# First layer of a GNN and mixture-of-experts kernel: VectorE's two nested loops become one loop over pairs of steps

### What does this kernel compute?

```python
edge_index = jnp.stack([src, dst])
x = x + _L0_gnn_ref(_layernorm(x, axis=-1), L0_gnn_W, L0_gnn_b, edge_index)
x = x + _L0_ffn_ref(_layernorm(x, axis=-1)[None], ...)[0]

# the first layer
xt = jnp.einsum('ni,oi->no', x, W) + b
out = jax.ops.segment_sum(xt[src], tgt, num_segments=num_nodes)
deg = jax.ops.segment_sum(jnp.ones_like(tgt, dtype=x.dtype), tgt, num_segments=num_nodes)
out = out / (deg + 1.0)[:, None]
```

### Which lines change?

VectorE runs one loop over half the steps with two steps in its body, as TensorE and ScalarE do. It reads no numbers per tile any more. The base of the tile's keys and the flag of its first pass come from `step_now`, two slots of two values; GpSimd writes a step's slot in `fetch`, ahead of the indirect DMA that brings the step's edges, from `step_src`, which it fills per tile with a copy and a memset and after each pass with a memset. `fresh` now has one value for each parity of step, and VectorE copies the flag into it at k = 6. `later` is gone. `degrees` multiplies the degree + 1 with the rows' scale ahead of the reciprocal, so that `means` goes away. The address of the PSUM sums is now a constant for each parity.

```diff
@@ -120,7 +120,7 @@
     WSTEP = NE_X * D * HID // P // NT
     WIDE = NE_X * D * HID // P - (NT - 1) * WSTEP
     IP, IS, IHALF = 0, NT, 2 * NT + 1
-    FIN = 9
+    FIN = 8
 
     xpad = nc.dram_tensor("x_pad", ((NT + 2) * P, D), F32, kind="Internal").ap()
     xnext = nc.dram_tensor("x_next", ((NT + 2) * P, D), F32, kind="Internal").ap()
@@ -202,7 +202,8 @@
         low16 = sb("low16", [P, CK], F16, g1)
         acc_y = sb("acc_y", [P, AGW], F32, g1)
         fresh = sb("fresh", [P, 4], F32, g1)
-        later = sb("later", [P, 2], F32, g1)
+        step_now = sb("step_now", [P, 2, 2], F32, g1)
+        step_src = sb("step_src", [P, 2], F32, g1)
         info = sb("info", [1, IHALF + 1], I32, g1)
         latch = sb("latch", [1, 8], I32, g1)
         tiles = sb("tiles", [1, NT], I32, g1)
@@ -645,12 +646,15 @@
                 return (nc.gpsimd.tensor_copy(H[:, ds(tile, 1), :].rearrange("p a n -> p (a n)"), hst[:, :]),
                         nc.gpsimd.tensor_copy(latch[:, 2:3], latch[:, 3:4]))
 
-            def fetch(q):
+            def fetch(q, now=True):
 
                 pool.wait_ge(eb_turned, q + 1)
                 pool.sem_inc(pool_pace, 1)
-                keeps.link(nc.gpsimd.tensor_scalar(row_idx[:, :], row_at[:, :], float(ALLROWS), None, ALU.min),
-                           nc.gpsimd.tensor_copy(latch[:, 3:4], latch[:, 4:5]))
+                ready = [nc.gpsimd.tensor_scalar(row_idx[:, :], row_at[:, :], float(ALLROWS), None, ALU.min),
+                         nc.gpsimd.tensor_copy(latch[:, 3:4], latch[:, 4:5])]
+                if now:
+                    ready.append(nc.gpsimd.tensor_copy(step_now[:, ds(q & 1, 1), :].rearrange("p a n -> p (a n)"), step_src[:, :]))
+                keeps.link(*ready)
                 pool.sem_inc(pool_pace, 1)
                 pool.indirect_dma_start(eb[0:CK, :], None, etab, bass.IndirectOffsetOnAxis(ap=row_idx[:, 0:1], axis=0)).then_inc(erows_in, 16)
 
@@ -659,18 +663,20 @@
             with pool.Fori(0, NT) as u:
                 q0 = steps_before(pool, u)
                 passes = passes_of(pool, u)
+                nc.gpsimd.tensor_copy(step_src[:, 0:1], base_of[:, ds(u, 1)])
+                nc.gpsimd.memset(step_src[:, 1:2], 0.0)
                 nc.gpsimd.tensor_copy(row_at[:, :], jf[:, ds(u, 1)]).then_inc(pool_rows, 1)
                 pool.wait_ge(pool_rows, u + 1)
                 pool.sem_inc(pool_pace, 1)
                 with pool.Fori(0, passes) as p:
                     with keeps.body(q0 + p, 4):
                         fetch(q0 + p)
-                        keeps.link(*keep(q0 + p, u),
+                        keeps.link(*keep(q0 + p, u), nc.gpsimd.memset(step_src[:, 1:2], 1.0),
                                    nc.gpsimd.tensor_scalar(row_at[:, :], row_at[:, :], float(P // GRAIN), None, ALU.add))
                     pool.sem_inc(kept, 1)
             Q = all_steps(pool) * 2
             with keeps.body(Q, 4):
-                fetch(Q)
+                fetch(Q, now=False)
                 keeps.link(*keep(Q))
             pool.sem_inc(kept, 1)
             for n in range(1, 4):
@@ -1383,10 +1389,10 @@
                 return (vec.tensor_scalar(kint[:, :], turned_i, 7, None, ALU.arith_shift_right),
                         vec.tensor_scalar(lowi[:, :], turned_i, P - 1, None, ALU.bitwise_and))
 
-            def make_keys(q, u):
+            def make_keys(q, h):
 
                 v.wait_ge(oh_ready, q * SCN + 1)
-                fin.link(vec.tensor_scalar(keyf[:, :], kint[:, :], base_of[:, ds(u, 1)], float(FAR), ALU.subtract, ALU.min),
+                fin.link(vec.tensor_scalar(keyf[:, :], kint[:, :], step_now[:, h, 0:1], float(FAR), ALU.subtract, ALU.min),
                          vec.tensor_copy(low16[:, :], lowi[:, :]))
                 fin.link(vec.scalar_tensor_tensor(key16[:, :], keyf[:, :], -float(FAR), iota_win[:, :], ALU.max, ALU.subtract))
 
@@ -1401,16 +1407,13 @@
             def add_sums(n, h):
 
                 v.wait_ge(dense_done, n + 1)
-                vec.scalar_tensor_tensor(acc_y[:, :], acc_y[:, :], fresh[:, 0:1], PSF[:, ds(h * 512 + PSY * 512, AGW)],
+                vec.scalar_tensor_tensor(acc_y[:, :], acc_y[:, :], fresh[:, h:h + 1], PSF[:, (h + PSY) * 512:(h + PSY) * 512 + AGW],
                                          ALU.mult, ALU.add).then_inc(added, 1)
                 v.wait_ge(added, n + 2)
 
             def degrees():
-                fin.link(vec.tensor_scalar(dgs[:, 0:1], acc_y[:, D:D + 1], 1.0, None, ALU.add))
-                fin.mark(vec.reciprocal(dgs[:, 1:2], dgs[:, 0:1]))
-
-            def means():
-                fin.link(vec.tensor_scalar(dgs[:, 2:3], dgs[:, 1:2], wsc[:, 3:4], None, ALU.mult))
+                fin.link(vec.tensor_scalar(dgs[:, 0:1], acc_y[:, D:D + 1], 1.0, wsc[:, 2:3], ALU.add, ALU.mult))
+                fin.mark(vec.reciprocal(dgs[:, 2:3], dgs[:, 0:1]))
 
             def add_mean(n):
                 v.wait_ge(x_in, n * 16 + 16)
@@ -1445,10 +1448,8 @@
 
                 if k == 5:
                     degrees()
-                if k == 6:
+                if k == 7:
                     fin.catch()
-                    means()
-                if k == 7:
                     add_mean(n)
                 if k == 9:
                     fin.catch()
@@ -1470,44 +1471,36 @@
             link(*take_run())
             v.sem_inc(keys_taken, 1)
             fin = Chain(v, body_steps)
-            with v.Fori(0, NT) as u:
-                q0 = steps_before(v, u)
-                passes = passes_of(v, u)
-                vec.memset(fresh[:, 2:3], 0.0).then_inc(left_steps, 1)
-                v.wait_ge(left_steps, u + 1)
-                v.sem_inc(dve_go, 1)
-                with v.Fori(0, passes) as p:
-                    q = q0 + p
-                    with fin.body(q, FIN + 5):
-                        make_keys(q, u)
+            half = all_steps(v)
+            with v.Fori(0, half) as i:
+                for h in range(2):
+                    q = i * 2 + h
+                    with fin.body(q, FIN + 4):
+                        make_keys(q, h)
                         for k in range(SCN):
                             one_hots(q, k)
                             if k == 14:
                                 v.wait_ge(eb_turned, q + 3)
                                 fin.mark(*take_run())
+                            if k == 4:
+                                add_sums(q, h)
                             if k == 6:
-                                fin.mark(vec.tensor_copy(fresh[:, 0:2], later[:, :]), vec.memset(fresh[:, 2:3], 1.0))
-                            if k == 4:
-                                add_sums(q, q & 1)
-                                fin.mark(vec.tensor_copy(later[:, :], fresh[:, 1:3]))
+                                v.sem_inc(dve_go, 1)
+                                fin.mark(vec.tensor_copy(fresh[:, h:h + 1], step_now[:, h, 1:2]))
                             ready_node(q, k)
                         fin.catch()
                         v.sem_inc(keys_taken, 1)
-                    v.sem_inc(dve_go, 1)
-            Q = all_steps(v) * 2
+            Q = half * 2
             for n in range(2):
-                with fin.body(Q + n, FIN + 5):
-                    fin.skip(3)
+                with fin.body(Q + n, FIN + 4):
+                    fin.skip(4)
                     add_sums(Q + n, n)
-                    fin.skip(1)
-                    fin.mark(vec.tensor_copy(fresh[:, 0:1], fresh[:, 1:2]))
                     for k in range(5, SCN):
                         ready_node(Q + n, k)
             v.wait_ge(kept, Q + 4)
             v.wait_ge(xstored, Q * 16 + 48)
             v.wait_ge(b1_in, 16)
             steps = Chain(v, left_steps)
-            steps.n = NT
             v.wait_ge(seen, Q + 3)
             steps.link(vec.tensor_reduce(wmax[0:NE_X * HID // P, 2:3], b1_see[:, :], AX.X, ALU.max, apply_absolute_value=True))
 
```

### What does the profiler show before the change?

One profiled execution on the slowest core, in us unless ns is written; L12 is line 12 of the kernel. 1 busy time (PEld: TensorE's weight loads), 2 busy tenths in 40 slices (PEclk: granted clock), 3 DMA queues, 4 the chain that ended last, 5 costly groups with the idle time before them and its releaser, 6 DMA issues. The chain is left out here.

```text
span 2740.9 us, 78368 instructions
## 1 busy us (share of the span) xinstructions
PE 2351.8 (86%) x26231; PEld 1938.8 (71%) x26231; DVE 2207.2 (81%) x7485; ACT 1683.7 (61%) x2363; POOL 1099.5 (40%) x1499
## 2 busy tenths in 40 slices
PE   4678899998899975888888988888888669999999
PEld 3567787777777764777777777777777546666666
DVE  7878888888888866999999998989899875565556
ACT  3545555555555536777777777777777545555554
POOL 1023322222322225777777777777777300000000
PEclk8989999999999996999999999999999889999999
DMA  5300000000000023212121221212121110000000
GB/s 161 125 15 24 24 24 24 24 24 24 24 24 24 24 82 81 36 32 36 32 36 32 36 36 32 36 32 36 32 36 32 50 36 15 15 8 15 15 8 17
DMA packets 112472, 97.63 MB, mean 36 GB/s; under 512 B 41851, under 2 KB 96027, under 8 KB 112315
## 3 DMA queue, kind: packets, MB, share of 16 engines
q1 hardware_dynamic: 83675, 85.14, 10.5%
q0 software_dynamic: 28768, 12.15, 4.8%
HBM read 79.84 MB, written 23.76 MB: 38 GB/s over the span
## 5 line engine op out<-in xcount | busy, mean ns | idle before, releaser
L699 POOL DMA_INDIRECT rows<-att_table,istage x848 | 839.5, 990 | 282.8 <-issue 280.0
L1060 PE MATMUL PS<-M,S 128*128 128x260 f16 x6784 | 791.6, 277 | 158.7 <-DVE M L1618 158.5
L1060 PEld LDWEIGHTS PS<-M,S 128*128 128x128 f16 x6784 | 657.6, 98 | 273.7 <-issue 166.8
L761 ACT CAST C<-PS 128x392 f16<-128x392 f32 x800 | 400.8, 501 | 405.0 <-PE PS L983 405.0
L991 PE MATMUL PS<-XR,C 128*128 128x257 f16 x2499 | 610.2, 279 | 0.0
L992 PE MATMUL PS<-XR,C 128*128 128x256 f16 x2499 | 609.8, 278 | 0.0
L823 ACT ACTIVATE ST<-lob,minus_node 128x1024 f16<-128x1024 f16 x432 | 460.0, 1135 | 4.6 <-DMA lob<-lo_rows 4.6
L828 ACT ACTIVATE ST<-ST 128x4096 f16<-128x4096 f16 x108 | 390.7, 3617 | 0.1
L1396 DVE TENSOR_TENSOR Sl<-iota_two,low 128x512 f16<-128x512 f16 x800 | 353.6, 442 | 32.1 <-DVE shift L1441 7.9
L983 PE MATMUL PS<-OHC,Sl 128*128 128x98 f16 x3200 | 286.6, 212 | 80.0 <-DVE OHC L1398 79.8
L983 PEld LDWEIGHTS PS<-OHC,Sl 128*128 128x128 f16 x3200 | 227.3, 100 | 126.7 <-issue 93.8
(11 more groups left out here) (326 smaller groups left out, 2466.7 us busy)
## 6 DMA issues: line engine op xcount, KB each, us to landing
lob<-lo_rows SPq DMA_DIRECT2D x108, 256.0 KB
rows<-att_table,istage POOLq DMA_INDIRECT x848
xin<-x_pad SPq DMA_DIRECT2D x50, 128.0 KB
x_next<-xnew SPq DMA_DIRECT2D x50, 128.0 KB, 1.7
XR<-x_next SPq DMA_DIRECT2D x7, 896.0 KB, 11.2
x_pad<-in_x_dram SPq DMA_DIRECT2D x1, 6250.0 KB
out_dram<-XR SPq DMA_DIRECT2D x12, 512.0 KB
W_see<-in_L_ffn_W_dram SPq DMA_DIRECT2D x100, 56.0 KB
```

The costliest lines, as they stand in the source:

```text
L699: pool.indirect_dma_start(rows[:, h, k, :], None, atable, bass.IndirectOffsetOnAxis(ap=istage[:, h * BC + k:h * BC + k + 1], axis=0)).then ...
L761: nc.scalar.copy(C[:, h, :, k * CPS * WN:(k + 1) * CPS * WN].rearrange("p a (w r) -> p w a r", r=WN), PS[:, k % 2, 0:CPS * KW].rearrange(" ...
L1060: last = nc.tensor.matmul(PS[:, j, 0:HIV], S[:, h, r, j * P:(j + 1) * P], M[:, h, r, part * HIV:(part + 1) * HIV], start=False, stop=False ...
```

### What were the times without the change?

| | before |
|---|---|
| median of 3 runs | 2749.38 us |
| the profiled execution, own time | 2742.74 us |
| its span | 2740.9 us |
| TensorE busy | 2351.8 us, 86% |
| VectorE busy | 2207.2 us, 81% |
| ScalarE busy | 1683.7 us, 61% |
| GpSimd busy | 1099.5 us, 40% |
| mean granted TensorE clock | 0.956 |

### Faster or slower?

Run time went down by 4.3%.

The changed kernel took 2630.89 us (median of 4 runs, 2627.97 to 2634.61), the kernel before 2750.61 us (4 runs, 2748.79 to 2752.52). The ratio, taken over the runs, is 0.9572, with a 95% interval of 0.9561 to 0.9584; by the two medians alone it would be 0.9565. The forecast was 2636.0 us. The profiled execution took 2627.97 us with a span of 2626.2 us, 114.7 less than before.

The account below looks back on a forecast made before the run. VectorE's gap between steps, which TensorE waits for, was taken as the bound. 48 boundaries give 110.9 us, the 49th 0.49, the last step 0.49, the start 1.5: 113.4 off 2749.4 gives 2636.0 us, range 2624 to 2668.

Parts of the forecast that it names:

- The boundary that replaces the gap: Between VectorE's steps: like the last tile's inner back edge, 0.20 us idle with a 15.11 us period, or a bit less.
- term (a): Inside VectorE's step: removing the copy into later gains 0.10 us.
- Term (b): VectorE at k = 6: copy, memset and means with its wait, 0.54 us, become one copy; gain 0.44 us.
- Term (c): VectorE's degree instruction: a second operand from memory costs 0.05 us a step.
- Drawn-out one-hots: VectorE's step: both large GpSimd copies always draw out one-hots, 0.63 us in all, included in the 15.11 us starting period.
- rival 3: In the loop: TensorE alone bounds, step 14.5 us, time 2630; counted with the main forecast, no chance of its own.
- GpSimd's small copies: Rival in VectorE's step: two copies draw out one-hots by 0.21 to 0.45 us each, time 2656 to 2681; chance 0.15.
- a gap every second step: Rival on TensorE or ScalarE: loop ends or small waits cost 0.3 to 0.6 us a step, 2651 to 2666; chance 0.12.
- The doubled body: Rival at VectorE's 25 back edges: instructions fetched anew, slower, 2786 us at 6 us each; chance 0.02.
- The gap did not stay: Rival between VectorE's steps: loop register work keeps the gap, only 24 us gained, time 2725; chance 0.03.
- The clock: TensorE in the loop: clock should be full, 1.00, with gaps of about 0.1 us instead of 2.16.
- The start: Ahead of VectorE's first step: one number read instead of two, no memset or wait; gain 1.5 us, from 0.43 to 2.06.

Follow-up runs that it names:

- e8: Kernel before with one of VectorE's two register loads per tile replaced by the tile's number; ratio 0.9909 to the kernel before.
- e10: Kernel before with both of VectorE's register loads per tile replaced by register arithmetic, flag and its wait kept; ratio 0.9792 to the kernel before.
- e9: Changed kernel with one step instead of two in VectorE's loop body, parity in a register; ratio 0.9601 to the kernel before.
- e5: Changed kernel with GpSimd's two large operations per step cut to 16 columns; ratio 0.9585 to the kernel before.
- e1: Changed kernel with 4 of 49 source tiles left out of TensorE's sums; 2626.75 us, ratio 0.9563 to the kernel before.
- e4: Changed kernel with eight more 128x2 copies on GpSimd in each step; ratio 0.9580 to the kernel before.
- e2: Changed kernel with the old degrees and means, so only the loop is changed; ratio 0.9655 to the kernel before.
- e7: Kernel before without the memset of the flag and the wait for it, register loads kept; ratio 0.9975 to the kernel before.
- e11: Kernel before without both register loads, the flag's memset and its wait; ratio 0.9756 to the kernel before.
- e3: Kernel before with only the degree taking the rows' scale, nested loops and flag copies kept; ratio 0.9967 to the kernel before.

### Why was the prediction right, and where it was not?

- **What bounded the kernel before**: right. VectorE's gap in front of each tile was what TensorE waited for, and taking pieces out of it moved the time (e8, e10).
- **The boundary that replaces the gap**: the forecast took 0.57 us from the last tile's second pass. It became 0.38. A one-step loop would have had 0.59 (e9), so the row was a fair measure of a loop's end; that the boundary without a branch, and the one with it, would both be 0.19 us shorter was allowed for as "a bit less" and not counted.
- **What leaves VectorE inside a step**, forecast as 0.10 + 0.44 - 0.05 = 0.49: term (a) missed. The one-hot behind `add_sums` starts 0.60 us after it, before as after (717.25 to 717.85, 478.01 to 478.61), and so it does in e5, where nothing is drawn out: the copy into `later` had cost nothing. The line of before that the earlier trace rows leave out:

```profile
717.25 0.47 DVE L1404 SCALAR_TENSOR_TENSOR acc_y<-acc_y,fresh,PS 128x257 f32<-128x257 f32 x1
```

  Term (b) was 0.54 - 0.06 = 0.48, as a copy that nothing waits for costs 0.06. Term (c) was 0.06. Together 0.42. The two errors, 0.19 too much for the boundary and 0.07 too much for the gain, partly cancel in the forecast's 14.62 for VectorE; put right they make 14.50, and e1 measured 14.55.
- **The wait for the reciprocal moved to k = 7**: free, as forecast.
- **Drawn-out one-hots**: the forecast charged both large operations of GpSimd, 0.63 us. VectorE by itself pays that (e1: 0.65 by the two lines shown); in the changed kernel only one is drawn out, by 0.20 to 0.24, as the other falls in VectorE's wait for TensorE.
- **What bounds the kernel after**: the forecast had 14.5 us for TensorE and 14.62 for VectorE, "nearly level, and VectorE is just ahead as the bound". Measured: 14.50 and, with TensorE out of the way, 14.55. The step is TensorE's, so it was its rival 3 that came true on this point, by 0.05 us.
- **The number**: the forecast was 5.1 us too high, and little of that is a term of the sum. The profiled execution was forecast as 2629.3 and took 2627.97, 1.3 less. The other 3.7 us are the distance from the profiled run to the median, 6.6 us before and 2.9 after, which is chance. Within the 1.3 us larger terms cancel: the inner steps gained 2.42 us each and not 2.31, 5.2 in all, while the first step gained 1.15 instead of 2.31, and the start with what lies behind the last keys came out 2.9 us worse than the sum has them. That the sum is right to 1.3 us is luck in part; that it is right to 6 us is not.
- **The other rivals**: GpSimd's small copies draw out nothing (e4). Neither TensorE nor ScalarE shows a gap every second step; TensorE is busy 14.47 and 14.53 us of two adjacent steps of that length, and ScalarE's longest gap in them is 0.77 us in both. The sums of `dense`, which the forecast had ready some 2.4 us before `add_sums`, came 0.84 us before it (477.17 and 478.01); it did not have to wait. The doubled body needs no fetch: between 160 and 870 us both queues of instruction fetches again had 3 packets, as in the earlier trace rows, and the body of two steps is faster than that of one. The gap did not stay.
- **GpSimd's room**: right. Its wait for `hst` fell from 6.9 to 4.4 us a step.
- **The clock**: right, but for the first step (0.77). Over the loop it went from 0.96 to 0.99, and it was 1.00 in each of the 47 inner steps. What the fuller clock gave can be read from steps of the kernel before in which no one-hot is drawn out: 16.89 us at 0.90 and 16.71 at 1.00, here.

```profile
629.15:645.86 16.71, 14.68 (x169) 13.15 (x169) 13.86 (x53) 8.96 (x20) 4.80 (x11) 1.00 0.09 25
```

  With 16 of 47 steps at 0.90, it is an estimate of 3 us of the 115.6. The forecast has no term for it; it lies in the mean of 16.93 from which the sum starts.
- **The start** was taken as 1.5 and was 1.3 us, and the stages behind the loop got 2.2 us longer. By the other runs' profiles, both are no more than two profiles differ by, so neither is shown to come from the change.

The Trainium skill (SBUF — State Buffer, Who interferes with whom) says that a VectorE instruction with two SBUF inputs contends with a GpSimd instruction that reads SBUF. The large reads agree, 0.2 and 0.4 us each (e1, and none in e5); for reads of 2 columns no run shows a one-hot that lasts longer (e4).

### What carries over to other kernels?

A number that a loop loads into a register each time round cost VectorE's sequencer 0.58 and 0.69 us here, with the register operations behind it, and on an engine that others wait for, this is paid every time round. Let an engine with room write what the step needs, and give the busy engine one loop with a count loaded once. When two engines end up level, a wait between them is not slack: test it by taking work from the one, from the other and from both, since only the last says what the next gain would be. Within a step, what cost was an instruction that waits for the one before it (0.52 us at k = 6 in e2), not one that nothing waits for (0.06 us).

### What was not expected of the hardware?

A wait shown behind a memset, 0.43 us in front of the keys, was worth only 0.17 to 0.21 us when the memset was removed (e7, e11), as the sequencer's own register work had run beside it. And a GpSimd operation of 128x256 draws out not only one-hots: VectorE's cast of 128x64 beside one took 0.39 us instead of 0.19 (e3). Nor is it always VectorE that pays: in 14 steps of e9 it was GpSimd's operation that lasted some 1.5 us instead of 0.4 to 0.65, and no one-hot was drawn out.
